# Adding x in the spline layer: four matmuls with the identity against an addition on VectorE

### Which function is being tuned?

```python
def _spline_bases(x, grid, spline_order):
    xg = x[..., None]
    bases = ((xg >= grid[:-1]) & (xg < grid[1:])).astype(x.dtype)
    for k in range(1, spline_order + 1):
        left = (xg - grid[:-(k + 1)]) / (grid[k:-1] - grid[:-(k + 1)]) * bases[..., :-1]
        right = (grid[k + 1:] - xg) / (grid[k + 1:] - grid[1:-k]) * bases[..., 1:]
        bases = left + right
    return bases

def _L0_conv_ref(x, grid, W):
    return jnp.einsum('...ck,ck->...c', _spline_bases(x, grid, 3), W)

def _gn(v, G=16, eps=1e-5):
    g = v.reshape(B_, H_, W_, G, C_ // G)
    m = jnp.mean(g, axis=(1, 2, 4), keepdims=True)
    s = jnp.var(g, axis=(1, 2, 4), keepdims=True)
    return ((g - m) / jnp.sqrt(s + eps)).reshape(v.shape)

x = x + _L0_conv_ref(_gn(x), L0_conv_grid, L0_conv_W)
x = x + _L1_conv_ref(_gn(x), ...)   # DCT and FFT along the image, and a 32x32 product
x = x + _L2_conv_ref(_gn(x), ...)   # a scan over the image's rows
x = x + _L3_conv_ref(_gn(x), ...)   # FFT in both directions, and a 32x32 product
```

### What does the change do?

Before, four matmuls a chunk bring x itself into bank 1 through the identity, the spline's matmuls accumulate on it, and `finish` writes X. After, these four are gone, and bank 1 starts with the first of the spline's matmuls. `finish` writes its sum into YS, over one of its own operands, and an addition of YS to X, `residual`, follows on VectorE after the third clamp. TensorE's reuse of a bank waits for this addition now (`x_summed`).

```diff
+            spline_ready = S("spline_ready")
...
                     def finish(i):
                         eng.wait_ge(weighed, p * NSC + i + 1)
-                        eng.scalar_tensor_tensor(X[:, chunk(i)], PS[:, i % 4 * 2 + 1, :], kappa, YS[i % 2],
-                                                 ALU.add, ALU.add).then_inc(x_summed, 1)
+                        eng.scalar_tensor_tensor(YS[i % 2], PS[:, i % 4 * 2 + 1, :], kappa, YS[i % 2],
+                                                 ALU.add, ALU.add).then_inc(spline_ready, 1)
+
+                    def residual(i):
+                        eng.wait_ge(spline_ready, p * NSC + i + 1)
+                        xc = X[:, chunk(i)]
+                        eng.tensor_tensor(xc, xc, YS[i % 2], ALU.add).then_inc(x_summed, 1)
 
                     for i in range(NSC + 2):
...
                             clamp(i, 2)
+                        if i >= 2:
+                            residual(i - 2)
+                        if i < NSC:
                             hold(i)
...
                         if i >= 4:
                             eng.wait_ge(x_summed, p * NSC + i - 3)
-                        for q in range(Q):
-                            eng.matmul(PS[q * C:(q + 1) * C, i % 4 * 2 + 1, :], ident[:, q * C:(q + 1) * C],
-                                       X[:, chunk(i)], start=True, stop=False)
                         for d in range(3):
...
-                                                      start=(d == 0 and part == 0), stop=(d == 2))
+                                                      start=(d == 0), stop=(d == 2))
```

### What did one profiled run look like?

How to read it: one execution, slowest core, us unless ns; L and a number is a source line. 1 busy time by engine, 2 the same in 40 slices (tenths; PEclk the granted TensorE clock), 3 DMA queues, 4 the chain that set the end, 5 groups by cost and what they waited for, 6 DMA issues and landing times. The chain is left out here.

```text
span 9621.5 us, 184658 instructions
## 1 busy us (share of the span) xinstructions
PE 7630.9 (79%) x67232; PEld 4008.3 (42%) x67232; DVE 6715.8 (70%) x10660; ACT 5672.1 (59%) x6624; POOL 605.1 (6%) x263
## 2 busy tenths in 40 slices
PE   5976976985996895896797697688888777777877
PEld 2242243343243233234225224466666445454544
DVE  6966966976986885895796696677776545454454
ACT  5944952962971881891792593466665444444544
POOL 0000000000000000000000000244443000000000
PEclk9988988988997997998898898899998888888988
DMA  7817836844944853962980981688886422344442
GB/s 189 211 60 225 218 85 192 222 113 156 228 120 156 219 141 128 231 168 83 247 198 36 262 211 54 195 217 217 212 215 202 143 86 103 127 149 149 141 145 84
DMA packets 1152947, 1572.51 MB, mean 163 GB/s; under 512 B 59281, under 2 KB 846993, under 8 KB 1109137
## 3 DMA queue, kind: packets, MB, share of 16 engines
q1 hardware_dynamic: 1152144, 1561.70, 58.9%
HBM read 1024.60 MB, written 536.87 MB: 162 GB/s over the span
## 5 line engine op out<-in xcount | busy, mean ns | idle before, releaser
L505 ACT ACTIVATE arena<-arena,spline_knots 128x2048 f32<-128x2048 f32 x1536 | 2970.6, 1997 | 272.7 <-DVE arena L465 272.5
L522 PE MATMUL ps<-arena,spline_weights 128*32 128x512 f32 x24576 | 2743.8, 595 | 130.9 <-ACT arena L505 130.9
L465 DVE TENSOR_SCALAR arena<-arena,spline_knots 128x2048 f32<-128x2048 f32 x1536 | 2059.8, 1343 | 330.9 <-PE ps L522 177.9
L522 PEld LDWEIGHTS ps<-arena,spline_weights 128*32 128x32 f32 x24576 | 747.2, 110 | 2046.4 <-issue 1604.1
L1026 PE MATMUL ps<-images,w_taps 128*128 128x256 f32 x4096 | 1029.2, 412 | 278.8 <-DVE images L997 234.0
L997 DVE SCALAR_TENSOR_TENSOR images<-ps,small,images 64x256 f32<-64x256 f32 x2048 | 989.4, 483 | 272.9 <-ACT images L947 214.3
L1012 POOL TENSOR_TENSOR images<-images 128x1024 f32<-128x1024 f32 x256 | 603.5, 2358 | 6764.1 <-ACT images L967 6764.1
L1026 PEld LDWEIGHTS ps<-images,w_taps 128*128 128x128 f32 x4096 | 812.0, 205 | 495.7 <-issue 270.9
L830 PE MATMUL ps<-images,wc_scaled 128*128 128x512 f32 x2048 | 955.1, 607 | 35.6 <-ACT arena L846 26.8
L593 DVE BATCH_NORM_STATS2 stats<-images 128x6 f32<-128x512 f32 x1024 | 615.4, 678 | 234.5 <-DMA images<-mid 226.6
L670 ACT ACTIVATE arena<-ps 128x512 f32<-128x512 f32 x1024 | 532.1, 604 | 292.7 <-PE ps L611 292.7
(11 more groups left out here) (114 smaller groups left out, 6875.7 us busy)
## 6 DMA issues: line engine op xcount, KB each, us to landing
arena<-turned_x SPq DMA_DIRECT2D x2048, 256.0 KB, 4.9
arena<-in_x SPq DMA_DIRECT2D x512, 256.0 KB, 5.2
turned_x<-images SPq DMA_DIRECT2D x128, 1024.0 KB, 7.4
mid<-images SPq DMA_DIRECT2D x32, 4096.0 KB, 27.5
images<-mid SPq DMA_DIRECT2D x64, 2048.0 KB, 19.2
mid<-images SPq DMA_DIRECT2D x64, 2048.0 KB, 13.3
images<-mid SPq DMA_DIRECT2D x128, 1024.0 KB, 20.5
out<-arena SPq DMA_DIRECT2D x512, 256.0 KB, 3.4
```

The costliest lines, as they stand in the source:

```text
L465: eng.tensor_scalar(SQ[n % 4], U4[i % 3], ktab[:, at + d:at + d + 1], ktab[:, at + 3 + d:at + 4 + d], ALU.max, ALU.min).then_inc(clamped, 1)
L505: eng.activation(SQ[n % 4], SQ[n % 4], ACT.Square, bias=ktab[:, at + 8 + d:at + 9 + d]).then_inc(squared, 1)
L522: last = eng.matmul(PS[q * C:(q + 1) * C, i % 4 * 2 + part, :], diag[:, at:at + C], SQ[n % 4][:, q * SC:(q + 1) * SC], start=(d == 0 and p ...
```

### How fast was the old version?

| | |
|---|---|
| median of 3 runs | 9,629.87 us (9,628.74 to 9,638.76) |
| profiled execution | 9,623.15 us, its span 9,621.5 us |
| TensorE matmul | busy 7,630.9 us (79%) |
| VectorE | busy 6,715.8 us (70%) |
| ScalarE | busy 5,672.1 us (59%) |
| GpSimd | busy 605.1 us (6%) |
| mean granted TensorE clock | 0.903 of full speed |

### What was predicted before the run?

VectorE was to bound the spline stage at 6.25 us a chunk, 0.25 more than before: 460 x 0.25 = 115 us on 9,630 gives 9,745. With the clock risk, 9,748 us was predicted, between 9,700 and 9,825.

### What happened to the run time?

The edit cost 0.71% of the run time.

The changed kernel takes 9,695.84 us (median of 4 runs, 9,691.15 to 9,710.51) against 9,629.31 us before (9,621.84 to 9,638.76): a ratio of 1.0071, with a 95% interval from 1.0054 to 1.0089. It is slower, by about 67 us.

What follows compares the result with a forecast made beforehand.

Steps and rivals of the forecast that it cites:

- which engine takes over: Spline stage, per chunk: TensorE falls to 5.14 us, ScalarE keeps 5.81, VectorE needs 6.25 and sets the pace.
- how much of the addition VectorE's wait hides: VectorE's chunk in the spline stage: its 0.38 us wait for TensorE swallows 0.38 us of the addition, no more.
- the addition's own step: New 128x512 addition on VectorE: 716 ns in another layer, about 0.63 us here because neighbours overlap a little.
- the loads that were to swallow the addition: Start of a pair: the remaining 153 us of VectorE idle, mostly load waits, swallow the addition in perhaps 50 chunks.
- the forecast of 115 us: Spline stage over the run: 460 chunks paying 0.25 us each, added to 9,630 us.
- The risk that was named: TensorE's small gaps could lower its clock to 0.91, making its chunk 5.65 us and stalling VectorE; some tens of us allowed.

### Why was the prediction right about the cause and wrong about the size?

**The main cause.** After the change VectorE sets the pace of the spline stage. A chunk took 6.00 us before, with TensorE busy throughout; after, VectorE is busy for 80.00 us of 80 and a chunk takes 6.15 us. VectorE's other work is 5.55 us and the new addition adds 0.60 us. With the matmuls put back beside the addition the kernel takes 9,689.37 us, about as long as without them (9,695.84); with the addition cut to half of its columns it takes 9,571.71 us, less than before the change (9,629.31); without the addition and the matmuls it takes 9,469.38 us. So the time is that of the addition on VectorE, and what TensorE saves lies off the path once the addition is there. Nor does TensorE's later release matter: after the change, 374.2 of the 374.7 us for which its spline matmuls sat idle end with ScalarE's squares.

**Right: which engine takes over, and the way the time goes.** The prediction had TensorE at 5.14 us a chunk after the change, ScalarE at 5.81 and VectorE as the new limit, and the time longer. Its figure for ScalarE was somewhat high: without the addition and the matmuls ScalarE sets the pace at 5.68 us, which is its work without waits.

**Wrong: how much of the addition VectorE's wait hides.** This is the step that failed. The prediction took VectorE's work before as 6.00 less the recorded wait of 0.38 us, 5.62 us, and said that the wait swallows 0.38 us of the addition and no more, while saying itself that neighbours overlap. Measured, it is 5.55 us. The recorded wait begins at the end of the operation before it, and an operation that has to wait also loses the overlap it would have had: `weigh` starts at 202.81 in the trace before and the next clamp at 203.93, 1.12 us later, where the next start comes 0.66 us after it when nothing waits (302.77 to 303.43 in the trace after). The `weigh` of the trace before:

```profile
202.81 0.74 DVE L477 SCALAR_TENSOR_TENSOR arena<-arena,small,ps 128x512 f32<-128x512 f32 x1
```

The wait therefore hid 0.46 us of the addition. The order of VectorE's operations is no part of the difference: only the addition was put in.

**Wrong by less: the addition's own step.** It was put at 0.63 us, from a 716 ns addition of the same shape in layer 3. In this place it is recorded at 690 ns and moves the next start by 0.60 us. The two errors together, 0.08 and 0.03 us with their roundings, turn 0.25 us a chunk into 0.15. The difference of two near numbers was the whole forecast, and a tenth of a microsecond in it is 40% of the answer.

**Wrong: the loads that were to swallow the addition.** The prediction took off some 50 of the 512 chunks for waits on loads. Those waits are still 150.1 us after the change (152.6 before), and they lie where there is no addition yet: in the first pair they are 15.26, 2.98 and 0.46 us, all ahead of its first addition at 159.11, and eight times their sum of 18.7 is the 150.1 but for half a microsecond. They swallow nothing. The deduction, 52 x 0.25 = 13 us, brought the forecast nearer to the measured time by luck. From the first clamp to the last `hold` the first pair pays 9.05 us, about 60 chunks at 0.15.

**Missed: the drain.** Before, TensorE was behind at the end of a pair, and the last `weigh` on VectorE waited 4.28 us for it; after, 0.85 us. With two more additions run there, the end of a pair gets 1.96 us shorter. So the stage pays 7.1 us in the first pair and 59 us in all eight; the forecast of 115 us was nearly double, and its range began at 9,700 us, just above the 9,695.84 measured. By an estimate from these numbers, of the 56 us between 115 and 59 some 46 (460 x 0.10) are the chunk's price and 16 (8 x 1.96) the drain, and 5 go the other way: some 36 more chunks pay 0.15 us than the forecast counted.

**The risk that was named did not come.** TensorE's granted clock was to fall with its gaps. It stayed at 1.00 in every 80 us from 180 to 500 us of the span, with TensorE busy for 75.0 of each 80, and in a stretch of 310 to 330 us of each of the other seven pairs. The 0.91 of the scan, where it is busy for 82.89 of 100 us, doesn't carry over to this stage.

**What stays open.** Some 9 us of the 68 between the two profiled spans lie outside the spline stage, where the programs are the same. They lie between the stages: from the end of one pair's spline stage to the first clamp of the next, the seven stretches are together 14 us longer after the change, by 0.2 to 5.7 us each, and what follows the last stage is 4.6 us shorter. They don't go with the addition, as the same seven stretches are 12.5 us longer in the kernel without the addition and the matmuls. Their cause stays open; runs of the kernel before spread over 17 us by themselves (9,621.84 to 9,638.76).

### What carries over to other kernels?

When work is moved from the engine that sets the pace to another, add up the other engine's work by the starts of its operations in a stretch without waits, not as the period less its recorded idle time; here the difference was 0.07 us in 6, more than a quarter of the 0.25 us a chunk that were forecast. Take the new limit as the largest of the engines' sums: TensorE 5.14, ScalarE 5.68, VectorE 5.55 plus the new work. With the addition over half of the columns the sum is 5.55 + 0.33 = 5.88 us, and the chunk took 5.88. There was room for up to 0.45 us on VectorE (6.00 - 5.55), which an addition of 256 columns fits (0.33 us) and one of 512 (0.60 us) doesn't. A stage's drain changes too when its limit moves to another engine, and is read from the last lines of the stage.

### What did the runs show of the hardware that was not expected?

- An operation of VectorE that finds its operands ready starts about 0.09 us before the recorded end of the one before it (0.75 us long, next start after 0.66). One that waits on the operation right before it doesn't: in the drain `weigh` at 538.15 takes 0.75 us and `finish`, which waits for it, starts at 538.94, 0.79 us later.
- A float32 addition of two tensors in SBUF costs about twice as much per column as a clamp with per-partition bounds: from 256 to 512 columns the addition's step grows by 0.27 us, 1.05 ns a column, while the clamp takes 1,345 ns for 2,048 columns and 544 ns for 512, that is 0.52 ns a column. The Trainium skill, page "VectorE: DVE Perf Modes", section "Why `tensor_tensor` can't do 2×_2P or 4×", says why: the faster mode reads one tensor through both read ports, and an addition of two tensors needs the second port for its second operand. These two rates agree with it.
- The layer-3 addition of the same shape takes 716 ns in both kernels, and this one 690. Which of the differences between the two places makes the 26 ns wasn't tried.
- TensorE kept its full granted clock of 1.00 after the change, with 74.97 of 80 us recorded as busy and one recorded gap of 0.39 us in a chunk of 6.15.
- A busy share made of matmul records can hide slack. A chunk's 48 spline matmuls follow one another in 5.14 us before the change (from 304.11 to the next group at 309.25). Without the addition and the selecting matmuls a chunk takes 5.68 us, and TensorE is still recorded busy for 80.00 us of 80; with matmuls and addition together it is too, with 6.00 us of matmuls in a chunk of 6.14.
